# The head of a conditional matrix kernel: first adapter by a countdown, first x by rows and TensorE, last two chunks turned behind z's first half

## The edit

- The first adapter's number: VectorE multiplies a countdown (8 - a for adapter a) with the 0/1 of the adapters in use, takes the maximum and turns it back into the number. The loads wait on that value; the list of all adapters is made later, by GpSimd, behind four chunks.
- The identity is added to the condition matrices by VectorE in place of GpSimd, between its last operation ahead of the second pair of small matmuls and their results.
- The loads' order: chunks 0 to 3, the table's move, x of slot 0 as two loads of 64 rows of 4 KB, with sample numbers read from the table's own first row, chunks 4 and 5, then 6 and 7, then x of slot 1 as eight loads (one for each sample and quarter of the partitions) in place of four.
- TensorE turns x of slot 0 as a ninth item behind chunk 3. Seven items (chunks 0 to 5 and x) are turned ahead of z's first half, which waits for the first five; chunks 6 and 7 are turned between z's halves.

```diff
...
     x_blocks = x.rearrange("n (b r) (a m) -> n b a r m", a=BLOCKS, r=BLOCK)
+    x_quarters = x.rearrange("n (b r) (a m) -> n a r b m", a=BLOCKS, r=BLOCK)
+    x_rows = x.rearrange("b c t -> (b c) t")
     out_rows = out.rearrange("b c t -> (b c) t")
...
         OWN_PLACE = 6
+        X0 = "x of slot 0"
+        TURN_ORDER = [0, 1, 2, 3, X0, 4, 5, 6, 7]
+        TURN_OF = {what: i for i, what in enumerate(TURN_ORDER)}
+        BEFORE_Z, FOR_FIRST_HALF = 7, 5
...
+            for c in range(3):
+                add_1_to_first(c)
+            pool.wait_ge(table_moved, 16)
+            nc.gpsimd.tensor_copy(slot_row[:, 1:LOOKED_UP + 1, CHUNKS_BEFORE], slot_row[:, 0:LOOKED_UP, CHUNKS]
+                                  ).then_inc(table_ready, 1)
+            add_1_to_first(3)
             pool.wait_ge(groups_made, 1)
...
-            pool.wait_ge(w0_loaded, 2 * 16)
-            nc.gpsimd.tensor_tensor(w0_nat, w0_nat,
-                                    two_ident[:].rearrange("p (n d) -> p n d", n=1).to_broadcast([P, NCOND, C]),
-                                    ALU.add).then_inc(w0_with_1, 1)
-            for c in range(2):
-                add_1_to_first(c)
-            pool.wait_ge(table_moved, 16)
-            nc.gpsimd.tensor_copy(slot_row[:, 1:LOOKED_UP + 1, CHUNKS_BEFORE], slot_row[:, 0:LOOKED_UP, CHUNKS]
-                                  ).then_inc(table_ready, 1)
-            for c in range(2, CHUNKS_PER_GROUP):
+            for c in range(4, CHUNKS_PER_GROUP):
                 add_1_to_first(c)
...
-            sp.wait_ge(groups_ready, 1)
-            first_ad = sp.value_load(group_row[0:1, 0:1], min_val=0, max_val=NAD - 1)
+            sp.wait_ge(first_known, 1)
+            first_ad = sp.value_load(first_row[0:1, 0:1], min_val=0, max_val=NAD - 1)
 ...
-                    sp.wait_ge(first_turned, NH * (c - OWN_PLACE) + NH)
+                    sp.wait_ge(first_turned, NH * TURN_OF[c - OWN_PLACE] + NH)
                 sp.dma_start(first_nat[c], adapter_rows[bass.ds((first_ad * CHUNKS_PER_GROUP + c) * P, P), :]
 ...
-            for c in range(2):
+            for c in range(4):
                 load_first(c)
 ...
             sp.dma_start(slot_row[:, 1:LOOKED_UP + 1, :], table_i[0:LOOKED_UP]).then_inc(table_moved, 16)
-            for c in range(2, 5):
+            _, first_samples = nc.values_load_multi_w_load_instructions(
+                table_i[0:1, SAMPLE_A:SAMPLE_B + 1], engines=[sp.engine], min_val=0, max_val=B - 1,
+                skip_runtime_bounds_check_because="the table is made on the chip, of clipped indices")
+            for k, sample in enumerate(first_samples):
+                sp.dma_start(x_in[0][k * C:(k + 1) * C, :], x_rows[bass.ds(sample * C, C), :]).then_inc(x0_loaded, 16)
+            for c in range(4, 6):
                 load_first(c)
...
+            def load_x1():
+                samples = look(sp, 1, SAMPLE_A, SAMPLE_B)
+                for half, sample in enumerate(samples):
+                    for a in range(BLOCKS):
+                        to = x_in[1][a * BLOCK:(a + 1) * BLOCK, half * HALF:(half + 1) * HALF]
+                        sp.dma_start(to.rearrange("r (b m) -> r b m", m=QUARTER),
+                                     x_quarters[bass.ds(sample, 1), a].rearrange("n r b m -> (n r) b m")
+                                     ).then_inc(x1_loaded, 16)
             def load_chunks(s):
...
             pairs_past = look_pairs_past(sp)
-            load_x(0, 0)
-            for c in range(5, CHUNKS_PER_GROUP):
+            for c in range(6, CHUNKS_PER_GROUP):
                 load_first(c)
-            load_x(1, 1)
-            sp.wait_ge(first_turned, NH * CHUNKS_PER_GROUP)
+            load_x1()
+            sp.wait_ge(groups_ready, 1)
+            sp.wait_ge(first_turned, NH * len(TURN_ORDER))
+            for h in range(2):
+                sp.sem_inc(x_loaded[h], PER_X)
             slot(0, 0)
...
-            def turn_first(c):
-                pe.wait_ge(first_with_1, c + 1)
+            def turn_first(i):
+                if TURN_ORDER[i] == X0:
+                    pe.wait_ge(x0_loaded, 32)
+                    nat = x_in[0][:]
+                else:
+                    pe.wait_ge(first_with_1, TURN_ORDER[i] + 1)
+                    nat = first_nat[TURN_ORDER[i]]
                 for n in range(NH):
-                    if c >= TURNS:
-                        pe.wait_ge(first_lo_made, NH * (c - TURNS) + n + 1)
+                    if i >= TURNS:
+                        pe.wait_ge(first_lo_made, NH * (i - TURNS) + n + 1)
                     for t in range(TPB):
-                        mm = nc.tensor.transpose(first_banks[c % TURNS][n][:, t * P:(t + 1) * P],
-                                                 in_tiles(first_nat[c])[:, n * TPB + t], ident[:])
+                        mm = nc.tensor.transpose(first_banks[i % TURNS][n][:, t * P:(t + 1) * P],
+                                                 in_tiles(nat)[:, n * TPB + t], ident[:])
                     mm.then_inc(first_turned, 1)
...
-            for c in range(CHUNKS_PER_GROUP):
-                turn_first(c)
+            for i in range(BEFORE_Z):
+                turn_first(i)
 ...
             def first_half(pair):
-                pe.wait_ge(xt_lo_made, 1)
-                pe.wait_ge(first_lo_made, NH * TPB)
+                pe.wait_ge(first_lo_made, NH * FOR_FIRST_HALF)
                 sum_z(0, 0, 0, pair)
...
             for_both(stores, first_half)
+            for i in range(BEFORE_Z, len(TURN_ORDER)):
+                turn_first(i)
             for_both(stores, second_half)
...
-            def keep_first_hi(c):
+            def keep_first_hi(i):
+                what = TURN_ORDER[i]
                 for n in range(NH):
-                    act.wait_ge(first_turned, NH * c + n + 1)
-                    nc.scalar.activation(w_hi[:, 0, n * TPB:(n + 1) * TPB, c * P:(c + 1) * P],
-                                         first_banks[c % TURNS][n][:].rearrange("p (t m) -> p t m", t=TPB),
+                    tiles = slice(n * TPB, (n + 1) * TPB)
+                    to = xt_hi[0][:, tiles] if what == X0 else w_hi[:, 0, tiles, what * P:(what + 1) * P]
+                    act.wait_ge(first_turned, NH * i + n + 1)
+                    nc.scalar.activation(to, first_banks[i % TURNS][n][:].rearrange("p (t m) -> p t m", t=TPB),
                                          ACT.Copy).then_inc(first_hi_made, 1)
...
-            for c in range(4):
-                keep_first_hi(c)
-            keep_xt_hi(0, 0)
-            for c in range(4, CHUNKS_PER_GROUP):
-                keep_first_hi(c)
+            for i in range(len(TURN_ORDER)):
+                keep_first_hi(i)
+            act.sem_inc(xt_hi_made, 1)
             keep_xt_hi(1, 1)
...
             nc.vector.tensor_scalar(col2, col_i[:], 2.0, None, ALU.mult)
+            nc.vector.tensor_scalar(countdown[:], col_i[0:1, 0:NAD], -1.0, float(NAD), ALU.mult, ALU.add)
             link(nc.vector.tensor_copy(col[:], col_i[:]))
 ...
             dve.wait_ge(counted, 1)
+            link(nc.vector.tensor_scalar(cnt[:, 1, :], counts_ps, 1.0, None, ALU.min))
+            link(nc.vector.tensor_tensor(countdown_used[:], countdown[:], cnt[0:1, 1, :], ALU.mult))
+            link(nc.vector.tensor_reduce(first_from_end[:], countdown_used[:], AX_X, ALU.max))
+            nc.vector.tensor_scalar(first_row[:], first_from_end[:], -1.0, float(NAD), ALU.mult, ALU.add
+                                    ).then_inc(first_known, 1)
             nc.vector.tensor_copy(looked[:, 0, :], ranks_ps)
-            nc.vector.tensor_scalar(cnt[:, 1, :], counts_ps, 1.0, None, ALU.min)
             link(nc.vector.tensor_scalar(pairs_i[:], counts_ps, 1.0, None, ALU.add))
...
             link(nc.vector.tensor_tensor(looked[:, 1:3, :], src[:], cnt[:], ALU.subtract))
-            nc.vector.tensor_tensor(is_group[:], looked[0:1, 2:3, :].to_broadcast([1, NAD, NAD]),
-                                    col[0:1, 0:NAD].rearrange("p (g u) -> p g u", u=1).to_broadcast([1, NAD, NAD]),
-                                    ALU.is_equal).then_inc(groups_made, 1)
             link(nc.vector.tensor_scalar(pair_count[:, 0:1], src[0:1, 0, NAD - 1:NAD], -1.0, None, ALU.add))
...
+            dve.wait_ge(w0_loaded, 2 * 16)
+            nc.vector.tensor_tensor(w0_nat, w0_nat,
+                                    two_ident[:].rearrange("p (n d) -> p n d", n=1).to_broadcast([P, NCOND, C]),
+                                    ALU.add).then_inc(w0_with_1, 1)
             dve.wait_ge(gathered, 1)
...
             nc.vector.tensor_copy(table_i[:], table[:]).then_inc(table_made, 1)
-            def keep_first_lo(c):
+            nc.vector.tensor_tensor(is_group[:], looked[0:1, 2:3, :].to_broadcast([1, NAD, NAD]),
+                                    col[0:1, 0:NAD].rearrange("p (g u) -> p g u", u=1).to_broadcast([1, NAD, NAD]),
+                                    ALU.is_equal).then_inc(groups_made, 1)
```

(54 more changed lines are left out.)

## What the kernel has to compute

```python
# x (128, 64, 1024) f32; itok_B_0_15 (128,) in 0..15; itok_B_3_7 (128,) in 3..7
# L0 weights (16, 64, 64); L1 weight (8, 1024, 1024)
W = weights[itok_B_0_15]
x = x + jnp.einsum('bct,bcd->bdt', x, W)      # condition matrix, over the 64 channels
w = weight[itok_B_3_7]
x = x + jnp.einsum('bsi,boi->bso', x, w)      # adapter matrix, over the 1024 positions
```

## The kernel as it stood

| | before |
|---|---|
| time, median of 3 | 839.08 us (838.96 to 839.45) |
| profiled execution | 839.37 us, span 837.6 us |
| PE busy over the span | 808.3 us (97%) |
| PE busy and granted clock, 15.8 to 23.3 us | 6.57 of 7.5 us, 1.00 |
| the same, 23.3 to 32 us | 1.16 of 8.7 us, 0.79 |
| the same, 32 to 37 us | 4.71 of 5 us, 0.69 |
| the same, 37 to 48 us (z of slot 0) | 11.00 of 11 us, 1.00 |
| the same, 48 to 60 us | 12.00 of 12 us, 1.00 |
| all waits of PE over the span | 7.0, 5.3, 4.7, 3.8, 1.5, 0.7 and 0.2 us, all before 37 us but the 0.7 |
| ScalarE's copy of a turned half chunk | 0.60 us |

### Its profile

The page is one execution under the profiler, slowest core; times in us unless marked ns, Lnnn a source line. Parts: engine busy times, 40 slices in busy tenths (PEclk is TensorE's granted clock), DMA queues, the critical chain, the costliest instruction groups (busy, mean ns, idle before and its releaser), DMA issues.

```text
span 837.6 us, 17056 instructions
## 1 busy us (share of the span) xinstructions
PE 808.3 (97%) x3572; PEld 668.7 (80%) x3573; DVE 449.6 (54%) x466; ACT 280.5 (33%) x515; POOL 26.9 (3%) x61
## 2 busy tenths in 40 slices
PE   3599999999999999999999999999999999999996
PEld 3588888888888888888888888888888888888885
DVE  5656666466666334666663467665444343344332
ACT  2333334324333233243332342433232332232232
POOL 3100000000000000000000000000000000000000
PEclk9899999999999999999999999999999999999999
DMA  4424443334343223343432334433232233232222
GB/s 145 142 98 134 134 130 120 120 125 135 116 134 95 85 82 113 125 135 115 135 97 83 123 116 135 135 115 99 84 101 68 88 87 88 75 97 85 79 90 75
DMA packets 66654, 90.84 MB, mean 108 GB/s; under 512 B 6228, under 2 KB 57428, under 8 KB 66644
## 3 DMA queue, kind: packets, MB, share of 16 engines
q1 hardware_dynamic: 56404, 57.16, 19.9%
q10 hardware_dynamic: 10240, 33.56, 15.1%
HBM read 57.15 MB, written 33.55 MB: 108 GB/s over the span
## 4 chain that ended last, share of the span: by engine, by line
PE 95%; DMA 2%; DVE 1%; issue 0%; SPq 0%; ACTq 0%; ACT 0%; POOL 0%; DVEq 0%
PE z_ps L431 14%; PE z_ps L430 14%; PE first_ps L431 14%; PE first_ps L430 14%; PE z_ps L433 14%; PE first_ps L433 13%; PE y_ps L445 4%; PE y_ps L446 4%; PE y_ps L444 4%; DMA x_in<-in_x_dram 1%; DMA slot_row<-table_i 0%; DMA ids_i<-in_itok_B_dram 0%; SPq L343 0%; DVE x_turned L715 0%; ACTq L192 0%
## 5 line engine op out<-in xcount | busy, mean ns | idle before, releaser
L430 PE MATMUL z_ps<-w_hi,xt_hi 128*128 (+1 forms) x528 | 205.5, 389 | 0.1
L431 PE MATMUL z_ps<-w_lo,xt_hi 128*128 (+1 forms) x528 | 205.4, 389 | 0.0
L430 PE MATMUL first_ps<-w_hi,xt_hi 128*128 x528 | 205.4, 389 | 0.0
L431 PE MATMUL first_ps<-w_lo,xt_hi 128*128 x528 | 205.4, 389 | 0.0
L433 PE MATMUL z_ps<-w_hi,xt_lo 128*128 (+1 forms) x512 | 199.2, 389 | 0.0
L433 PE MATMUL first_ps<-w_hi,xt_lo 128*128 x480 | 186.7, 389 | 0.0
L715 DVE STREAM_TRANSPOSE x_turned<-x_in 128x1024 f32<-128x1024 f32 x67 | 143.6, 2144 | 29.8 <-issue 19.9
L524 ACT ACTIVATE xt_hi<-x_turned 128x1024 fp32r<-128x1024 f32 x67 | 71.1, 1061 | 233.9 <-DVE x_turned L715 233.9
L724 DVE TENSOR_TENSOR xt_lo<-x_turned,xt_hi 128x1024 fp32r<-128x1024 f32 x62 | 76.0, 1226 | 77.2 <-ACT xt_hi L524 77.2
L430 PEld LDWEIGHTS z_ps<-w_hi,xt_hi 128*128 128x128 f32 x528 | 99.1, 188 | 21.0 <-issue 0.3
L431 PEld LDWEIGHTS first_ps<-w_lo,xt_hi 128*128 128x128 f32 x528 | 99.1, 188 | 20.7
(11 more groups left out here) (119 smaller groups left out, 443.5 us busy)
## 6 DMA issues: line engine op xcount, KB each, us to landing
x_in<-in_x_dram SPq DMA_DIRECT2D x272, 128.0 KB
out_dram<-y ACTq DMA_DIRECT2D x128, 256.0 KB, 3.1
w_nat<-in_L_cond_weight_dram SPq DMA_DIRECT2D x128, 128.0 KB
w_nat<-in_L_cond_weight_dram SPq DMA_DIRECT2D x4, 512.0 KB, 6.6
w_turned<-in_L_cond_weight_dram SPq DMA_DIRECT2D x2, 512.0 KB, 3.8
y<-in_L_cond_weight_dram SPq DMA_DIRECT2D x2, 512.0 KB, 8.2
x_turned<-in_L_cond_weights_dram SPq DMA_DIRECT2D x2, 256.0 KB, 3.7
ids_i<-in_itok_B_dram SPq DMA_DIRECT2D x2, 0.5 KB, 2.1
```

What stands on the lines that cost most here:

```text
L430: nc.tensor.matmul(to, xt_hi[h][:, t, :], whi, start=(t == 0), stop=False)
L431: mm = nc.tensor.matmul(to, xt_hi[h][:, t, :], wlo, start=False, stop=last and not pair)
```

## Timing with the edit

New time over old: 0.9978, so close to no change.

The median of 12 runs is 837.63 us (836.06 to 839.68) beside 839.44 us (838.36 to 839.80) for the kernel before: ratio 0.9978, interval 0.9971 to 0.9986. That is 1.8 us faster, where 8 were forecast. The profiled execution took 836.56 us beside 839.37, 2.81 less.

A forecast was written before the change was run, and what follows sets the result against it. TensorE was taken as the bound from 36.94 us on, so only the head could pay: 12.4 us earlier z, less 3.8 given back, leaves 8.6, less 0.5 kept; 839.1 - 8.1 = 831.0 us, range 828.5 to 834.5.

The forecast's parts named there:

- 8.1 us of earlier start: Whole kernel: z's 12.4 us earlier start, less 3.8 us given back and 0.5 us kept, taken from 839.1 us.
- every microsecond by which z's steady stream starts earlier should reach the end: From 36.94 us on: TensorE is the bound, with waits under 1 us, so the head's whole gain shortens the time.
- The forecast checked VectorE for slot 1 alone: Slot 1: x ready at about 39.4; VectorE, free at 33.9, needs 4.4 us and fits if x lands by 35.
- The first loads go out: Head: the countdown follows the counts at 6.42 in four 0.2 us links, so loads go near 8.2, not 11.38.
- landed near 20: Head: x of slot 0, issued near 16.5 us as whole 4 KB rows like a chunk, lands near 20.
- z starts at 24.74 (24.5): Head: with 0.5 us for the identity and 1.2 us for eight transposes, z starts near 24.5, 12.4 us earlier.
- chunks 6 and 7 plus the wait behind them: Between z's halves: two turns of 1.22 us and a wait of 1.4 us give back 3.8 us.
- slot 1 starts at 39.95 us (39.4): Start of slot 1 after the change: its x must be ready at about 39.4 us.
- The start of slot 1 before: The old start of slot 1, 48.1 us, used in the slower case that ends at 841 us.
- the 0.5 us kept for the clock and small waits: Allowance of 0.5 us, taken off the 8.6 us gain that was left.

## Looking back

### Why the prediction was wrong

The forecast was 831.0 us, by 8.1 us of earlier start; the change brought 1.8 us.

**Main cause.** The earlier start is real: in the profiled executions slot 1's first matmul moved from 47.91 to 39.95 us, 7.96 us. But what follows it, the rest of the kernel, became longer, from 791.46 to 796.61 us. TensorE now waits for VectorE in the eight slots in which VectorE turns the second adapter's chunks. Those slots take VectorE 12.41 us on average in the changed kernel and TensorE 12.24, so a margin once lost there isn't won back. In one of them, with a single sample, TensorE needed only 10.43 us from the start of one y to the next, twice, and now takes 11.81 and 11.53: 2.5 us, half of the loss, arise at that slot. The margin was lost to ScalarE, whose first store of y took 5.08 us to issue (0.78 at most before) and held back the rounding of x by 4 us. With slot 0's stores left out, the rest is 792.26 us and the median 834.40, in place of 837.24 for the changed kernel (both with the slot table read as 16-bit entries); with the stores left out and 1.2 us less of VectorE's work a slot, the rest is 791.33, as before the change: all of the 5.15 us is found. The same lighter VectorE work in the kernel before brings nothing (839.13 beside 839.25 us). In medians these two reliefs are worth 3.1 us together (837.24 to 834.18) of the 6.3 us by which the gain fell short of the forecast; the other half lies, by the trace of the kernel with both, in the head, told below.

**The step that failed** is "every microsecond by which z's steady stream starts earlier should reach the end". It took the fact that TensorE is busy all the time from 36.94 us on for a bound that nothing else came near. The trace before held the warning: VectorE placed w_parts only 4.9 us ahead of its use (60.67 and 65.59), slot after slot, so an 8 us earlier start had to be matched by VectorE. VectorE gained less at the start than TensorE: its transpose of slot 2's x moved from 50.00 to 42.52, 7.5 us, its placing of slot 1's w_parts only from 60.67 to 54.97, 5.7 us, as the chunk ahead of it came late (a wait of 1.70 us for it). The forecast checked VectorE for slot 1 alone. Nor is 12.41 us a fixed price of VectorE's slot: in the kernel before, the seven transposes of x from 61.99 to 147.46 us stand 12.21 apart, with the same work. Why they stand further apart after the change isn't shown.

**What came as forecast, in this one trace.** The first loads go out at 8.24 us (8.2 forecast); x of slot 0 is turned from 20.75 (landed near 20); z starts at 24.74 (24.5); chunks 6 and 7 plus the wait behind them cost 4.0 us (34.37 less 24.74, less 5.6 for the half; 3.8 forecast); slot 1 starts at 39.95 (39.4). The start of slot 1 before was put at 48.1; the row has 47.91.

**The second term that missed** is the 0.5 us kept for the clock and small waits. The head differs between executions, and the profiled execution of the changed kernel has it at its best. In five other traces of changed kernels slot 1 starts at 40.45 to 43.49 us. (The kernel before varies too: with less VectorE work from slot 2 on, its head differs only in how the slot table is read, and slot 1 starts at 46.31 and not 47.91.) In the two with the latest start, 42.20 and 43.49, the granted clock fell to half, 1.2 GHz, at 34.97 and 36.62 us, just as z's second half began behind TensorE's wait of 2.1 us for chunks 6 and 7, and that half then took 7.1 to 7.2 us, not 5.6. In the other four traces of changed kernels the same wait stands, 2.1 us too, and the clock stays at 1.00. In the kernel before the clock fell too (0.50 at 30 to 34 us), but ahead of z, while transfers set the pace. The Trainium skill, "TensorE: Matmul & The Clock Gate", section "What's actually happening", says that the clock is halved when the engine has been little busy and that activity releases it; the traces agree as to the levels, 0.50 and 1.00, and as to idle time ahead of the fall. In the trace with the latest start z also starts 1.9 us later (26.66), so that only 4.4 us of earlier start were left. That kernel, with both reliefs and no later wait, has a median gain of 4.6 us (834.18 beside 838.75), not 8: some 3.5 us of the forecast would have been missing even without the lost margin. The other timed executions have no traces, only a mean granted clock. With slot 0's stores left out the four runs sort by it: 832.71 us at 0.999, 834.04 at 0.997, 834.77 at 0.993 and 835.54 at 0.992. In the changed kernel, 0.993 to 0.999 over 12 runs, the times do not sort so, and how often the clock falls inside z isn't known.

**Open.** Why that issue takes 5.1 to 5.3 us isn't settled. In the three traces that have it, it starts 0.4 to 0.8 us behind the start of SyncE's burst of four x loads (54.46 and 54.10 us in one); before the change the store came 3.6 us behind (61.33 and 57.71) and was short. But that moment alone isn't it, and neither is the queue's first use: with slot 0's stores left out, that queue's first store began at 66.88, 0.8 us behind the start of such a burst at 66.11, and took 0.59 us. With slot 0's stores issued by SyncE ahead of that burst, the two took 2.27 us together, SyncE's longest issue in the whole run was 2.80 us, and the kernel took 835.26 us.

### What to carry to other kernels

An engine that is busy all the time can still have a follower just behind it. Before forecasting an earlier start, read in several slots how long each operand is ready ahead of its use, and how long the supplier's slot is: the lead that survives is bounded by that margin, unless the supplier starts earlier by as much or has slots clearly shorter than the consumer's. Look for slots in which the consumer has less to do and the supplier has not: here one such slot cost 2.5 us. An issue of a store on an engine that also computes is part of that engine's chain (here 5.08 us of ScalarE's). And read a head from several executions before pricing it: slot 1's start differed by 3.5 us in six traces.

### What the hardware showed that was not expected

- One store's issue on ScalarE's queue took 5.08, 5.23 and 5.30 us in three traces, at the same place, where 0.48 us is the median; its data moved only after it.
- The loads of x and of chunks as 32-row blocks move slowly: from 47 to 60 us of the changed kernel, with such loads queued, the DMA engines are busy 0.28 of the time at 97 GB/s. By whole rows, in the head, it is 1.01 and 392 GB/s (20 to 24 us). The Trainium skill, "DMA: Bandwidth & Descriptors", section "Why a DMA increments its semaphore by 16 and not by 1", says that a DMA uses the largest number of engines up to 16 that divides the slowest dimension of both its patterns. Here the source's slowest dimension is 4; an estimate from that page is then 4 of 16 engines, a share of 0.25, and the trace, with 0.28, agrees.
- x of slot 0 by rows was issued at 16.10 us and turned from 20.75; in blocks it was issued from 18.48 and turned from 30.52.
